# Pairwise bilinear scores in fp32: forty quad jobs recast as twenty merged pairs of eight-field jobs

**Profiler page.** The page is one execution under the profiler, slowest core; times in us unless marked ns, Lnnn a source line. Parts: engine busy times, 40 slices in busy tenths (PEclk is TensorE's granted clock), DMA queues, the critical chain, the costliest instruction groups (busy, mean ns, idle before and its releaser), DMA issues.

```text
span 573.4 us, 21496 instructions
## 1 busy us (share of the span) xinstructions
PE 557.7 (97%) x10112; PEld 193.4 (34%) x10112; DVE 536.8 (94%) x470; ACT 39.2 (7%) x45; POOL 451.2 (79%) x150
## 2 busy tenths in 40 slices
PE   4999999999999999999999999999999999999987
PEld 1123333333333433333333333333333333333332
DVE  3999999999999999999998999999999999999975
ACT  0000001000010001000000000100010000100000
POOL 1899879859777798688878779597777977779593
PEclk9999999999999999999999999999999999999999
DMA  8953464845764555859998856664577466674632
GB/s 278 404 191 107 97 174 93 236 103 149 183 159 94 162 155 123 206 138 303 314 283 241 233 115 170 150 171 104 107 199 194 106 140 145 164 214 110 159 77 74
DMA packets 38201, 97.87 MB, mean 171 GB/s; under 512 B 3936, under 2 KB 21344, under 8 KB 33760
## 3 DMA queue, kind: packets, MB, share of 16 engines
q0 software_dynamic: 4896, 35.65, 32.3%
q1 hardware_dynamic: 30768, 56.37, 28.6%
q10 hardware_dynamic: 2448, 4.46, 2.1%
HBM read 56.10 MB, written 4.72 MB: 106 GB/s over the span
## 4 chain that ended last, share of the span: by engine, by line
PE 95%; DVE 2%; DMA 1%; SPq 1%; issue 1%; ACT 0%
PE tps L360 72%; PE rps L427 20%; PE tps L368 2%; DVE prod L461 2%; DMA xs<-x_t 1%; SPq L244 1%; SPq L267 0%; SPq L266 0%; DVE sums L466 0%; ACT sums L291 0%
## 5 line engine op out<-in xcount | busy, mean ns | idle before, releaser
L461 DVE TENSOR_TENSOR prod<-tps,mult 128x1024 f32<-128x1024 f32 x437 | 499.6, 1215 | 30.3 <-PE tps L360 29.5
L360 PE MATMUL tps<-xs,weights 64*32 64x512 f32 x7680 | 452.9, 592 | 8.9 <-DMA xs<-x_t 7.4
L347 POOL TENSOR_TENSOR prod<-prod 128x2048 f32<-128x2048 f32 x78 | 357.1, 4591 | 94.4 <-DVE prod L461 92.4
L360 PEld LDWEIGHTS tps<-xs,weights 64*32 64x32 f32 x7680 | 144.2, 106 | 288.9 <-DVE prod L461 146.1
L427 PE MATMUL rps<-prod,ones_quad 64*32 64x512 f32 x1792 | 120.3, 589 | 1.9 <-issue 1.8
L333 POOL TENSOR_TENSOR prod<-prod,mult 128x1024 f32<-128x1024 f32 x27 | 66.2, 2453 | 4.6 <-ACT prod L301 4.6
L301 ACT ACTIVATE prod<-tps 128x1024 f32<-128x1024 f32 x27 | 27.7, 1026 | 443.7 <-PE tps L360 443.7
L427 PEld LDWEIGHTS rps<-prod,ones_quad 64*32 64x32 f32 x1792 | 36.4, 107 | 62.7 <-issue 59.7
L345 POOL DMA_DIRECT2D prod<-prod x34 | 29.9, 878 | 15.7 <-DVE prod L461 13.0
L461 DVE TENSOR_TENSOR prod<-tps,xs 128x1024 f32<-128x1024 f32 x32 | 37.6, 1215 | 2.0 <-PE tps L360 2.0
L427 PE MATMUL rps<-prod,ones_pair 64*32 64x512 f32 x384 | 26.6, 590 | 1.0 <-issue 1.0
(11 more groups left out here) (3 smaller groups left out, 0.3 us busy)
## 6 DMA issues: line engine op xcount, KB each, us to landing
prod<-prod POOLq DMA_DIRECT2D x34, 1024.0 KB, 8.7
mult<-x_multipliers SPq DMA_DIRECT2D x21, 1024.0 KB, 7.7
xs<-x_t SPq DMA_DIRECT2D x31, 512.0 KB, 8.5
weights<-w_t SPq DMA_DIRECT2D x112, 128.0 KB, 4.8
sums_t<-sums ACTq DMA_DIRECT2D x17, 256.0 KB, 5.3
weights<-w_t SPq DMA_DIRECT2D x24, 64.0 KB, 5.1
mult<-x_multipliers SPq DMA_DIRECT2D x4, 256.0 KB, 4.8
xs<-x_t SPq DMA_DIRECT2D x2, 256.0 KB, 4.0
```

The source lines that it names most:

```text
L347: nc.gpsimd.tensor_tensor(total, total, other, ALU.add).then_inc(added, 1)
L360: last = nc.tensor.matmul(tps[32 * q:32 * q + 32, buf, row, :], weights[E * row:E * row + E, slot, at:at + 32], x_part(row, k, c), start=T ...
L461: nc.vector.tensor_tensor(into, tps[:, i % TBUF], multiplier(m, h, c), ALU.mult).then_inc(prod_ready, 1)
```

**Starting point.**

- profiled execution, its time: 575.23 us
- its span: 573.4 us
- TensorE matmul busy: 557.7 us (97%)
- VectorE busy: 536.8 us (94%), 469 products and 1 copy
- GpSimd busy: 451.2 us (79%): 78 additions, 27 multiplies (2453 ns), 34 DMA issues (878 ns)
- ScalarE busy: 39.2 us (7%)
- DMA share of 16 engines: adds, loads, stores: 32.3%, 28.6%, 2.1%
- granted TensorE clock: 1.0 throughout

**Computes.**

```python
# r_x: (2048, 32, 64) fp32, kernel: (64, 496, 64) fp32
row, col = np.triu_indices(32, k=1)        # the 496 pairs of fields
p = x[:, row]
q = x[:, col]
out = jnp.einsum('bni,oni,bno->bn', p, kernel, q)
```

**Modification.** A new kind of job, the oct, meets a mover with eight fields and 16 of their inner values per chunk. Two octs `s = 0, 1`, placed one after the other, replace two quads `2p+1` and `2p` of one mover: the same eight chunks in two halves, both additions by DMA, and a third addition by GpSimd that merges the first oct into the second, after the work of two further halves. The merged pair is summed once and takes two places of a group. Ten pairs are made per batch half. Ones for octs are built by eight small DMAs. GpSimd multiplies the first chunk of every first oct and of every quad that DMA adds (one in five of the remaining 72). Multipliers get four slots instead of three, `prod0` eight buffers instead of nine, and loads are sorted by when they may start, not below zero, and then by need.

```diff
-P0BUF = 9
+P0BUF = 8
-MBUF = 3
+MBUF = 4
+WLEAD = 6
...
+OCTS = {3: (2, 5, 8, 10, 11), 2: (2, 5, 7), 1: (1, 3), 0: ()}
+PLAIN_AGAIN = PLAIN[:5] + [PLAIN[6], PLAIN[5]] + PLAIN[7:]
...
+    for p in sorted(OCTS, reverse=True):
+        octs = OCTS[p] if b == 0 else OCTS[p][::-1]
+        quads = []
+        for g in (2 * p + 1, 2 * p):
+            ks = [k for k in range(2 * g) if k not in octs]
+            quads += [[("quad", g, k)] for k in (ks if b == 0 else ks[::-1])]
+
+        at = [(i + 1) * len(quads) // (len(octs) + b) for i in range(len(octs))]
+        for n, quad in enumerate(quads, 1):
+            items.append(quad)
+            items += [[("oct", (p, s), octs[i]) for s in range(2)] for i in range(len(octs)) if at[i] == n]
...
-DMA_ADDS = {m for n, m in enumerate(QUADS) if n >= 8 and n % 3 == 1}
-GPSIMD_MULTIPLIES = {m for n, m in enumerate(QUADS) if n >= 4 and n % 4 == 0}
+DMA_ADDS = {m for m in SPLIT if m not in QUADS} | {m for n, m in enumerate(QUADS) if n % 5 == 3}
+GPSIMD_MULTIPLIES = {m for m in DMA_ADDS if not takes_a_merge(m)}
+MERGE_LAG = 2
...
-        out.append((m - WBUF, m, ("weights", m)))
+        out.append((m - WLEAD, m, ("weights", m)))
...
-    return [what for _, _, what in sorted(out)]
+
+    return [what for _, _, what in sorted((max(when, 0), need, what) for when, need, what in out)]
...
-    return min(SUM_LAG, max(1, (NH - 1 - m) // 2 + 1))
+    return min(SUM_LAG, m + 2, max(1, (NH - 1 - m) // 2 + 1))
...
+            def merge(m):
+
+                for n in (m - 1, m):
+                    buf = split_before(n) % P1BUF
+                    pool.wait_ge(dma_added[buf], 16 * dma_adds_before(n + 1, buf))
+                total = prod0[:, m % P0BUF].rearrange("p c a n -> p (c a n)")
+                first = prod0[:, (m - 1) % P0BUF].rearrange("p c a n -> p (c a n)")
+                nc.gpsimd.tensor_tensor(total, total, first, ALU.add).then_inc(merged, 1)
...
+                if m - MERGE_LAG in MERGES:
+                    merge(m - MERGE_LAG)
...
+                elif job[0] == "oct":
+                    if m == MERGES[0]:
+                        pe.wait_ge(ones_oct_ready, 16 * 8)
+
+                    pe.wait_ge(merged, MERGES.index(m) + 1)
+                    ones = ones_oct[:, 28 - 2 * place:60 - 2 * place]
```

More of the change, by code:

```diff
@@ L32 @@
          ("pair", 2), ("diag", 3), ("pair", 1), ("pair", 0)]
+PLAIN_AGAIN = PLAIN[:5] + [PLAIN[6], PLAIN[5]] + PLAIN[7:]
 def jobs_in_order(b):
-    quads = [("quad", g, k) for g in range(FIELDS // 4 - 1, 0, -1)
-             for k in (range(2 * g) if b == 0 else range(2 * g - 1, -1, -1))]
-    spread = len(PLAIN) if b == 0 else len(PLAIN) - 1
+    items = []
+    for p in sorted(OCTS, reverse=True):
[8 more added lines that the diff above has]
+            items += [[("oct", (p, s), octs[i]) for s in range(2)] for i in range(len(octs)) if at[i] == n]
+    plain = PLAIN if b == 0 else PLAIN_AGAIN
+    spread = len(plain) - b
     out = []
-    for n, job in enumerate(quads, 1):
-        out.append(job)
-        out += [PLAIN[i] for i in range(len(PLAIN)) if min((i + 1) * len(quads) // spread, len(quads)) == n]
+    for n, item in enumerate(items, 1):
+        out += item
+        out += [plain[i] for i in range(len(plain)) if min((i + 1) * len(items) // spread, len(items)) == n]
     return out
@@ L51, with split, merged_into_next, takes_a_merge @@
 NJ = len(JOBS)
-GROUPS_OF_SUMS = -(-NH // PLACES)
+def split(m):
+    return HALVES[m][0][0] in ("quad", "oct")
+def merged_into_next(m):
+    return HALVES[m][0][0] == "oct" and HALVES[m][0][1][1] == 0
+def takes_a_merge(m):
+    return HALVES[m][0][0] == "oct" and HALVES[m][0][1][1] == 1
+SUMMED = [m for m in range(NH) if not merged_into_next(m)]
+PLACE_OF = {}
+group, place = 0, 0
+for m in SUMMED:
+    width = 2 if takes_a_merge(m) else 1
+    if place + width > PLACES:
+        group, place = group + 1, 0
+    PLACE_OF[m] = (group, place)
+    place += width
+GROUPS_OF_SUMS = group + 1
+def summed_through(group):
+    return sum(PLACE_OF[m][0] <= group for m in SUMMED)
 QUAD_CHUNKS = [(0, 0), (0, 1), (1, 0), (1, 1)]
@@ L59, in chunks_of, with split_before @@
 def chunks_of(m):
-    return QUAD_CHUNKS if HALVES[m][0][0] == "quad" else PLAIN_CHUNKS
+    return QUAD_CHUNKS if split(m) else PLAIN_CHUNKS
 CHUNKS = [(m, h, c) for m in range(NH) for h, c in chunks_of(m)]
+SPLIT = [m for m in range(NH) if split(m)]
 QUADS = [m for m in range(NH) if HALVES[m][0][0] == "quad"]
+MERGES = [m for m in range(NH) if takes_a_merge(m)]
 def chunks_before(m):
     return sum(len(chunks_of(p)) for p in range(m))
-def quads_before(m):
-    return sum(q < m for q in QUADS)
-DMA_ADDS = {m for n, m in enumerate(QUADS) if n >= 8 and n % 3 == 1}
-GPSIMD_MULTIPLIES = {m for n, m in enumerate(QUADS) if n >= 4 and n % 4 == 0}
+def split_before(m):
+    return sum(q < m for q in SPLIT)
+DMA_ADDS = {m for m in SPLIT if m not in QUADS} | {m for n, m in enumerate(QUADS) if n % 5 == 3}
+GPSIMD_MULTIPLIES = {m for m in DMA_ADDS if not takes_a_merge(m)}
+MERGE_LAG = 2
 def by_gpsimd(m, h, c):
@@ L94, in gpsimd_adds_before @@
 def gpsimd_adds_before(m):
-    return sum(q < m and q not in DMA_ADDS for q in QUADS)
+    return sum(q < m and q not in DMA_ADDS for q in SPLIT)
 def dma_adds_before(m, buf):
-    return sum(q < m and q in DMA_ADDS and n % P1BUF == buf for n, q in enumerate(QUADS))
+    return sum(q < m and q in DMA_ADDS and n % P1BUF == buf for n, q in enumerate(SPLIT))
 def movers_of(job):
@@ L105, in movers_of @@
         return DIAG[job[1]]
-    return (job[2] if job[0] == "quad" else 2 * job[1],)
+    return (2 * job[1] if job[0] == "pair" else job[2],)
 MULTIPLIERS = []
@@ L122, in halves_with_multiplier @@
     return [m for m in range(NH) if HALVES[m][0][0] != "pair" and multiplier_of(m) == i]
+SLOT_OF, NUMBER_OF, BEFORE = [], [], []
+occupants = [[] for _ in range(MBUF)]
+for i in range(len(MULTIPLIERS)):
+    slot = min(range(MBUF), key=lambda s: halves_with_multiplier(occupants[s][-1])[-1] if occupants[s] else s - MBUF)
+    SLOT_OF.append(slot)
+    NUMBER_OF.append(len(occupants[slot]))
+    BEFORE.append(occupants[slot][-1] if occupants[slot] else None)
+    occupants[slot].append(i)
 def halves_with_mover(k, b):
@@ L143, in loads_in_order @@
             users = halves_with_mover(k, b) + ([half_with_pair_multiplier(k, b)] if k % 2 else [])
-            free = -1
+            free = 0
             if b:
@@ L148, in loads_in_order @@
     for i in range(1, len(MULTIPLIERS)):
-        free = halves_with_multiplier(i - MBUF)[-1] if i >= MBUF else -1
+        free = halves_with_multiplier(BEFORE[i])[-1] if BEFORE[i] is not None else 0
         need = halves_with_multiplier(i)[0]
         out.append((max(free, need - LEAD), need, ("multiplier", i)))
-    return [what for _, _, what in sorted(out)]
+    return [what for _, _, what in sorted((max(when, 0), need, what) for when, need, what in out)]
 def lag_of(m):
-    return min(SUM_LAG, max(1, (NH - 1 - m) // 2 + 1))
+    return min(SUM_LAG, m + 2, max(1, (NH - 1 - m) // 2 + 1))
 def build(nc, x, xm, w, out):
@@ L181, in build @@
         ones_pair = sb("ones_pair", [128, 62])
+        ones_oct = sb("ones_oct", [128, 60])
         tps = ctx.enter_context(nc.psum_tensor("tps", [128, TBUF, 2, CH], f32))
@@ L191, in build @@
         ones_ready = sem("ones_ready")
+        ones_oct_ready = sem("ones_oct_ready")
         t_ready = sem("t_ready")
@@ L197, in build @@
         dma_added = [sem(f"second_products_{s}_added_by_dma") for s in range(P1BUF)]
+        merged = sem("oct_merged")
         half_summed = sem("half_summed")
@@ L206, in multiplier @@
                 return xs[:, 2 * job[1] + 1, part].unsqueeze(1).to_broadcast([128, 2, CH])
-            slot = multiplier_of(m) % MBUF
-            if job[0] == "quad":
+            slot = SLOT_OF[multiplier_of(m)]
+            if split(m):
                 return mult[:, slot, h, part].unsqueeze(1).to_broadcast([128, 2, CH])
@@ L223, in wait_for_multiplier @@
                 i = multiplier_of(m)
-                engine.wait_ge(mult_loaded[i % MBUF], 16 * (i // MBUF + (i % MBUF > 0)))
+                engine.wait_ge(mult_loaded[SLOT_OF[i]], 16 * (NUMBER_OF[i] + (SLOT_OF[i] > 0)))
         block = ctx.enter_context(nc.Block())
@@ L242, in load_weights @@
                     sp.wait_ge(t_ready, chunks_before(m - WBUF + 1))
-                width = 256 if job[0] == "quad" else 128
+                width = 256 if split(m) else 128
                 sp.dma_start(weights[:, slot, 0:width], w[JOBS.index(job), :, 0:width]).then_inc(weights_loaded[slot], 16)
@@ L255, in load_multiplier @@
                 kind, n, b = MULTIPLIERS[i]
-                if i >= MBUF:
-                    wait_for_products(halves_with_multiplier(i - MBUF)[-1])
+                slot = SLOT_OF[i]
+                if BEFORE[i] is not None:
+                    wait_for_products(halves_with_multiplier(BEFORE[i])[-1])
```

(73 more changed lines are left out.)

**After the run.** The edit cost 21.1% of the run time.

The kernel with the change takes 697.57 us (median of 4 runs, 695.65 to 699.27) against 575.88 us for the kernel before in the same comparison: a ratio of 1.2114, interval 1.2073 to 1.2155. The forecast was 560 us, in a range of 551 to 576. The profiled execution's span is 694.1 us.

What follows compares the result with a forecast made beforehand. TensorE and VectorE were taken to pace the kernel together, with VectorE's 529 us as the floor after the change; 573.4 - 8 - 6 (shorter mutual waits) - 2 = 557 us of span, 560 us as timed, range 551 to 576.

Steps and rivals of the forecast that it cites:

- The sum that gave 557 us of span: Whole kernel: 573.4 - 8 (VectorE) - 6 (shorter mutual waits) - 2 (start) = 557 us of span, 560 us as timed.
- its way to the other side: GpSimd stands in merges for adding DMAs queued behind loads, TensorE waits for product buffers: about 590 us; slower had chance 0.15.
- the 70 us to spare: GpSimd over the whole span: about 486 us busy of 557, leaving 70 us spare.
- The 5 us of standing: GpSimd at each merge, waiting for the pair's two adding DMAs: some 5 us each time, 100 us in all.
- 5.4 us of all sixteen DMA engines: Cost of one adding DMA, from 32.3% of 573.4 us over 34 of them; 20 more were to come.
- The estimate of 90% of the DMA engines: 20 more adding DMAs and 12 further multiplier loads of 1 MB lift the DMA engines from 64% to 90%.
- GpSimd's busy time was forecast at 486 us: GpSimd: additions stay at 78, seven multiplies and 20 DMA issues join, so 451 us become about 486 of 557.
- VectorE as the floor and its 8 us saved: VectorE multiplies 462 chunks instead of 469, 8 us less; its 529 us becomes the floor.
- about 20 of the 36 us: VectorE's idle time: about 20 of the 36 us in which it idles should stay.
- TensorE's wait for x tiles at the start: TensorE waits 7.4 us there; loads sorted by need may give 2 to 4 us more.
- the 17 us of TensorE: Twenty pairs summed once instead of twice: 20 TensorE passes fewer, about 17 us.

**Why the prediction was wrong.**

**The main cause.** The change made the kernel 21% slower, mainly because of its 20 merges on GpSimd. Without them, each oct summed by itself and all else as changed, the kernel took 590.5 us instead of 697.6. A merge needs two adding DMAs that were issued one behind the other a few microseconds earlier and, on the chain that sets the time, land 13 to 20 us after issue. GpSimd works its program in order, so it stood 144.0 us in front of the merges, and then had the merge (4.5 us) and the delayed additions, multiplies and DMA issues still to do. Those delayed adds held TensorE's product buffers and sums, TensorE held VectorE, and the next pair's DMAs were issued later again: merges came 33.0 us apart on average.

The Trainium skill, "PSUM — Partial Sum Buffer", section "Engine vs sequencer instructions", says that GpSimd's queue is strictly first in, first out. The trace agrees: in 430 to 440 us GpSimd did nothing but wait for a merge's DMAs. Between 425 and 442 us TensorE stood three times, 1.0 to 3.2 us each, for adding DMAs that GpSimd had issued at 418.5 to 424 us, after its standing before the merge of 406.6 us.

**The step that failed.** The sum that gave 557 us of span counted GpSimd as 486 us busy of 557 and gave no time at all to its standing in front of the merges. It measured 144.0 us, 7.2 us for each of the 20 merges on average and up to 14.0 us. The prediction did name this path as its way to the other side, and mis-sized it: 5 us of standing for each merge, 100 us in all, against 70 us that GpSimd had to spare, 590 us. With the measured standing the same reckoning gives 486 + 144 = 630 us, still 64 us short of the span of 694.1 us. So the larger error was the other half, the 70 us to spare. It was span minus busy time (557 - 486), as if idle time could be spent anywhere. With the merge placed four halves behind its pair instead of two, GpSimd's wait for DMAs fell to 9.1 us and it idled 94.4 us before additions for products of VectorE, and yet TensorE waited 42.2 us for merges and the kernel took 645.7 us. A likely reason, which no run isolates: when a merge comes due, the additions of the halves behind it are due too, and the idle time lies elsewhere. Wait and work can't simply be added up: shrinking the merges to 64 of 2048 columns gave 76.9 us, moving them two halves further 51.8 us, both together 101.1 us.

**The 5 us of standing had no row behind it.** The only time that the prediction gave for an adding DMA was 5.4 us of all sixteen DMA engines, which is about right as their load (5.2 us measured: 40.6% of 694.1 us over 54). What a merge waits for is the time to landing of two in a row, beside loads: 13.4 us as the median of one, and up to 20.2 us on the chain from issue to landing. The 8.7 us to landing that the page before showed for single DMAs already said more than 5.4.

**The estimate of 90% of the DMA engines was close, but its cost was left out.** In the kernel without merges the queues of adds, loads and stores show 47.7%, 34.2% and 2.0% of sixteen engines, 84% in all; no mean reaches the limit. The cost comes in stretches: at the start and where the batch half turns, loads of x and multipliers meet the adds, the engines are full, and a load of weights takes 23 to 28 us. With the octs' adding DMAs left out as well, the kernel took 568.6 us instead of 590.5 and TensorE's waits for weights vanished. The Trainium skill, "DMA: Bandwidth & Descriptors", section "Issuing engines are not separate DMA queues", says that DMAs started by different engines run on the same sixteen DMA engines and interleave. The runs agree that the engines are shared: the adds are issued by GpSimd and the weights by SyncE, and in 20 to 50 us the sixteen engines' share was 1.05 with the octs' adds and 0.85 without. The adds alone do not make this cost: with the merges and all adds in place and only the order of loads of before put back, the share in this stretch was still 1.04, but TensorE waited for no weights (19.5 us with the new order).

**The account.** 107.0 us for the merges (697.57 - 590.54) and 22.0 us for the octs' adding DMAs under the new order of loads (590.54 - 568.57), less the 7.3 us by which the kernel without merges and octs' adds beats the one before (575.88 - 568.57), are the 121.7 us lost. The terms hold for this order of leaving things out, and to some 3 us: the two executions of the kernel without merges took 587.90 and 593.19 us.

**What was right.** GpSimd's busy time was forecast at 486 us and is 484.5. VectorE as the floor and its 8 us saved fit the kernel without merges and octs' adds: VectorE has 7 chunks less, its busy time falls by 7.3 us (536.8 to 529.5) and the span by 7.0 us (573.4 to 566.4), though TensorE makes as many passes as before. The rest of the gain that was forecast did not show there: VectorE's idle time stayed at 36.9 us (36.6 before). The sum had not agreed with itself on this term: "about 20 of the 36 us" of idle time would give 529 + 20 = 549 us, while its 557 us leave 28. TensorE's wait for x tiles at the start fell from 7.4 to 4.8 us, a gain of the size forecast, but hardly by the sorting of loads that the forecast gave as its reason: with the order of before put back in the changed kernel it was 5.2 us, and other kernels with the new order show 4.9 to 6.7 us. That order did not matter to the whole either way: with it put back the kernel took 698.4 us.

**What stays open.** Whether 20 sums fewer, the 17 us of TensorE that the change was to save, would shorten the kernel at all. The kernel with 64-column merges four halves later has them and took 596.5 us, against 590.5 us with all the sums and no merges; but it still waited 8.4 us for merges, so it does not settle it. Other places of a whole merge than two and four halves later were not tried; the `prod0` buffers bound the lag. Nor was the kernel without merges run with the order of loads of before, which might regain its 15 us with all the octs' adds kept.

**What to carry to other kernels.**

Count an in-order engine's load as busy time plus the waits that its program order puts inside, and compare it with the time of one round of the kernel, not with the whole span: here an engine that was 70% busy, and the DMAs it waited for, made up 59% of the chain. When an instruction waits for a DMA that the same engine issued, put at least the landing time of everything queued with that DMA between the two, and check that the result is still in time for its reader. Before moving adds to DMA, look at the stretches in which the DMA engines are full already, not at their mean, and at the order in which urgent loads are issued there.

**What the runs showed of the hardware.**

The granted clock was the lower the more the kernel stalled: its mean was 1.0 before, 0.932 in the kernel with the change, 0.984 without merges and 0.998 without the octs' adds as well. Windows of the kernel with the change around one wait for weights (us, busy time and instructions of PE, PEld, DVE, ACT and POOL, granted clock, DMA share, GB/s):

```profile
281.00:288.00 7.00, 6.46 (x80) 1.87 (x88) 3.65 (x4) 0.00 (x0) 6.69 (x2) 0.62 0.58 221
288.00:300.00 12.00, 12.00 (x232) 3.86 (x224) 11.78 (x12) 0.00 (x0) 7.67 (x4) 1.00 0.92 178
```

TensorE had stood 4.64 us before 281.54 us; the four chunks that followed took 5.98 us where four usually take about 3.6 us, at a granted clock of 0.62 as the window's mean, which is a mix of 1.2 and 2.4 GHz. So this stall cost about 2.4 us beyond its own length. Over the whole kernel TensorE's matmuls of ordinary chunks, 7680 instructions each time, were busy 487.1 us with the change and 451.4 us without merges and octs' adds; the lower clock is part of that, and no run separates it from the 107.0 us of the merges.
